# Output projection moved behind the attention loop, layernorm squares into their own buffer, rope queue of four

## The diff under test

It does three things. The groups of output-projection slices 0 and 1 leave the attention loop, and all four slices run in the loop over `fq` behind it. The layernorm's square writes its unused result into GS rather than TRASH, and its sum is kept under a buffer name of its own. The rope queue holds up to four entries rather than three.

```diff
     def ln_statsA(uid, idx, src_ap, src_bufs, sum_eng="vector"):
+        sb2 = b_stat2[idx]
...
         p.add("scalar", lambda e, s=src_ap, st=st: e.activation(
-            TRASH[:, :], s, AF.Square, accum_out=STAT[:, st + 1:st + 2]),
-            reads=src_bufs, writes=[sb, b_trash], tag="lnsq%s" % uid)
+            GS.bitcast(BF16)[:, :], s, AF.Square, accum_out=STAT[:, st + 1:st + 2]),
+            reads=src_bufs, writes=[sb2] + b_gs, tag="lnsq%s" % uid)
...
-        p.add("vector", stats, reads=[sb], writes=[sb], tag="lnstat%s" % uid)
+        p.add("vector", stats, reads=[sb, sb2], writes=[sb], tag="lnstat%s" % uid)
...
-                if len(pend) > 3:
+                if len(pend) > 4:
                     emit_rope(*pend.pop(0))
...
-    wo_slice_load(0)
-    wo_slice_load(1)
-    wo_pend = []
-
     for c in range(TCH):
...
-            if wo_pend:
-                wo_group(*wo_pend.pop(0))
...
-        if c % 2 == 1:
-            for wfq in (0, 1):
-                for wct in (c - 1, c):
-                    wo_pend.append((wfq, wct))
-
-    while wo_pend:
-        wo_group(*wo_pend.pop(0))
...
-    for fq in (2, 3):
+    for fq in range(4):
```

More of the change, by code:

```diff
@@ L257, in build_program @@
     b_stat = [Buf("stat%d" % i) for i in range(16)]
+    b_stat2 = [Buf("statq%d" % i) for i in range(16)]
     b_t2 = Buf("t2")
```

## The program it belongs to

```python
xn = layernorm(x)
# linear attention, 16 heads of 128, 4 key/value heads
q, k = rope(xn @ Wq.T), rope(xn @ Wk.T); v = xn @ Wv.T
qf, kf = elu(q) + 1, elu(k) + 1
state = cumsum(kf[:, None] * v[None, :]); z = cumsum(kf)
attn = (qf @ state / (qf @ z + 1e-6)) @ Wo.T
# 8 experts (top 2) of 1408, and a shared expert of 5632
h = silu(xn @ w_gate[e]) * (xn @ w_up[e])
routed = sum_e combine[:, e] * (h @ w_down[e])
shared = sigmoid(xn @ gate_w) * ((silu(xn @ sw_gate) * (xn @ sw_up)) @ sw_down)
out = x + attn + routed + shared
```

## Baseline

| what | value |
|---|---|
| median of 3 runs | 3653.17 us (3650.98 to 4257.11) |
| profiled execution, its own time | 3652.15 us |
| its span | 3650.5 us |
| PE busy | 3325.3 us (91%) |
| DVE, ACT, POOL busy | 755.5, 386.4, 398.4 us |
| L875, L889, L927 in the chain that ended last | 25% each |

### One profiled run, no edit

How to read it: one execution, slowest core, us unless ns; L and a number is a source line. 1 busy time by engine, 2 the same in 40 slices (tenths; PEclk the granted TensorE clock), 3 DMA queues, 4 the chain that set the end, 5 groups by cost and what they waited for, 6 DMA issues and landing times.

```text
span 3650.5 us, 39135 instructions; the slowest of 8 cores (3637.2 to 3650.5 us)
## 1 busy us (share of the span) xinstructions
PE 3325.3 (91%) x15536; PEld 1558.4 (43%) x15536; DVE 755.5 (21%) x1526; ACT 386.4 (11%) x709; POOL 398.4 (11%) x365
## 2 busy tenths in 40 slices
PE   3577976559999999999999999999999999999998
PEld 2543323324444444444444444444444444444443
DVE  3433533321011021110201102011120110211102
ACT  3322422210000000000000000000000000000000
POOL 0000100000111101111011110111111111011110
PEclk9568986679999999999999999999999999999999
DMA  4043631014786667666676666767668676686764
GB/s 153 35 52 35 64 47 24 1 26 56 74 105 78 64 92 72 76 78 62 91 73 76 81 60 90 76 72 84 59 87 80 68 84 63 87 81 65 85 65 124
DMA packets 678657, 259.68 MB, mean 71 GB/s; under 512 B 596688, under 2 KB 674896, under 8 KB 675408
## 3 DMA queue, kind: packets, MB, share of 16 engines
q0 software_dynamic: 674448, 231.83, 57.9%
q1 hardware_dynamic: 2880, 16.98, 1.3%
q10 hardware_dynamic: 1152, 8.39, 0.7%
HBM read 480.58 MB, written 8.39 MB: 134 GB/s over the span
## 4 chain that ended last, share of the span: by engine, by line
PE 89%; DVE 3%; DMA 2%; ACT 2%; issue 2%; DVEq 1%; ACTq 1%; SPq 0%; POOLq 0%
PE ps L875 25%; PE ps L927 25%; PE ps L889 25%; PE ps L443 3%; PE ps L655 2%; PE ps L470 2%; PE ps L775 2%; PE ps L519 2%; PE ps L354 1%; DMA WA<-wqT 1%; PE ps L702 1%; DMA U<-woT 1%; ACT A L718 0%; DVE STAT L300 0%; DVEq L120 0%
## 5 line engine op out<-in xcount | busy, mean ns | idle before, releaser
L875 PE MATMUL ps<-XN,WA 128*128 128x512 bf16 x4224 | 957.1, 380 | 1.7 <-DMA WA<-wg 1.7
L889 PE MATMUL ps<-XN,WA 128*128 128x512 bf16 x4224 | 954.8, 379 | 0.0
L927 PE MATMUL ps<-U,A 128*128 128x512 bf16 x4224 | 913.6, 379 | 11.3 <-DVE A L904 11.3
L927 PEld LDWEIGHTS ps<-U,A 128*128 128x128 bf16 x4224 | 412.4, 98 | 512.4 <-issue 16.9
L875 PEld LDWEIGHTS ps<-XN,WA 128*128 128x128 bf16 x4224 | 413.8, 98 | 501.6 <-issue 4.8
L889 PEld LDWEIGHTS ps<-XN,WA 128*128 128x128 bf16 x4224 | 413.3, 98 | 498.4
L904 DVE TENSOR_TENSOR A<-GS,ps 128x512 bf16<-128x512 f32 x264 | 181.5, 687 | 1645.9 <-PE ps L889 1645.9
L900 ACT ACTIVATE GS<-ps 128x512 f32<-128x512 f32 x264 | 157.6, 597 | 2506.0 <-PE ps L875 2506.0
L945 DVE SCALAR_TENSOR_TENSOR OA<-ps,CMB,OA 128x512 f32<-128x512 f32 x256 | 180.5, 747 | 441.9 <-PE ps L927 441.9
L277 POOL DMA_DIRECT2D WA<-wg x88 | 100.5, 1142 | 860.2 <-PE ps L875 817.6
L443 PE MATMUL ps<-XN,WA 128*128 128x512 bf16 x640 | 148.3, 388 | 2.4 <-DMA WA<-wqT 2.4
(11 more groups left out here) (120 smaller groups left out, 1193.4 us busy)
## 6 DMA issues: line engine op xcount, KB each, us to landing
WA<-wg POOLq DMA_DIRECT2D x88, 512.0 KB, 6.8
WA<-wu POOLq DMA_DIRECT2D x88, 512.0 KB, 6.3
U<-wd POOLq DMA_DIRECT2D x32, 1408.0 KB, 11.0
WA<-swg POOLq DMA_DIRECT2D x44, 512.0 KB, 8.0
WA<-swu POOLq DMA_DIRECT2D x44, 512.0 KB, 8.7
U<-swd POOLq DMA_DIRECT2D x16, 1408.0 KB, 10.9
WA<-x_prefix ACTq DMA_DIRECT2D x8, 1024.0 KB, 4.8
OA<-x_main SPq DMA_DIRECT2D x8, 1024.0 KB, 20.1
```

The costliest lines, as they stand in the source:

```text
L875: ins = e.matmul(PS[bg][:, :], WA[:, gbase + ic * 128: gbase + (ic + 1) * 128], XN[:, ic * NT + tt * 512: ic * NT + tt * 512 + 512], start ...
L889: ins = e.matmul(PS[bu][:, :], WA[:, ubase + ic * 128: ubase + (ic + 1) * 128], XN[:, ic * NT + tt * 512: ic * NT + tt * 512 + 512], start ...
L927: ins = e.matmul(PS[pair[kk]][:, :], A1[:, i * NT + ct * 128: i * NT + ct * 128 + 128], UB[:, dbase + i * 512: dbase + (i + 1) * 512], sta ...
```

## Forecast, written ahead of the run

TensorE's in-order queue was taken as the bound. The move's 54 us less, layernorm's 7 us less and the ropes' 12 us more made 49 us less; 3 us taken back for a late load left 46: 3607 us, range 3590 to 3628.

## Timing with the edit

Change in run time: -1.5%.

The changed kernel took 3596.75 us (median of 10 runs) against 3654.23 us before (10 runs). The ratio is 0.9854 with a 95% interval of 0.9838 to 0.9869: 1.5% faster.

What follows compares the result with a forecast made beforehand.

Steps and rivals of the forecast that it cites:

- the main part: Attention loop and output projection: moving the groups behind the loop cuts 269.3 us to 215 us, 54 us less.
- a late load: Output projection behind the loop: slice 2's load ends late and takes back 3 us.
- A group in the loop hides nothing and costs over 6 us; behind the loop it costs 3.6 us: Output-projection groups: 6.8 us each inside the attention loop with nothing hidden, 3.6 us each behind it.
- what the four slices cost behind the loop: Output projection behind the attention loop: 57.3 us for each 16 groups, plus 3 us for the clock and 3 us for loading.
- the clock's rise: Start of the output projection behind the loop: the granted clock must rise again from 0.50, 3 us more.
- The loop itself: Attention loop without output-projection groups: 8 chunks of 19.4 us, 155 us.
- the stretch before: Kernel before, from the loop's start (551.7) to the start of the last two slices (821.0): 269.3 us.
- Without the groups each chunk takes 19.3 us: Attention loop: a chunk without output-projection groups took 19.3 us, and the bare chunks were forecast at 19.4 us each.
- the fear that bare chunks become slower when nothing holds the clock up: Attention loop: bare chunks cost 27 us, not 19.3; with rope tails 3660 us; no chance of its own given.
- The load of the third slice, 24.4 us, falls away: Output projection: slice 2 loads under slice 1, so the 24.4 us of its load falls away.
- Layernorm gains 7 us: Layernorm: the square no longer waits for VectorE's sum; normalisation moves up some 0.9 us in 8 rounds, 7 us less.
- The longer rope queue costs 12 us: Ends of three projections: one more rope after the last product, 4.1 us apart, 12 us more.

## Looking back

### Why the prediction was right

It said 3607 us, in a range of 3590 to 3628 us; the kernel took 3596.75 us, 1.5% less than before. The direction and the parts were right; the gain was forecast at 46 us and came to 55 us, because that of the main part was put 5 us too small and the cost of the longer queue 2 to 3 us too large.

- **The main cause is the move of the 16 output-projection groups behind the attention loop.** With that alone changed, the kernel took 3594 us against 3650 us, 56 us less. The forecast had 51 us for it (54, less 3 for a late load).
- **A group in the loop hides nothing and costs over 6 us; behind the loop it costs 3.6 us:** this was right. The reason, which the forecast didn't give, is mostly TensorE's clock. Attention leaves TensorE half idle, and the granted clock in it was 0.50. A single group of 16 products began at that level (1.2 GHz), and 9 to 14 of them went by before the clock rose (an estimate from 0.43 and 0.216 us for each): 5.3 to 6.4 us, where the one group in twelve that found the clock at 1.00 took 3.6 us. With the groups left in the loop, but four in a row, four took 16.4 to 16.9 us and the kernel 3626 us. Each single group also waited for ScalarE to finish the four heads ahead of it, 25.3 us in twelve waits; bundled, it was 6.0 us in three.
- **Where the 56 us come from.** On core 2, the slowest of before, the stretch from the end of the value projection to the end of the last slice went from 324.7 to 266.7 us with the move alone, 58.0 us less; the mean of the eight cores is 54.9 us, and the kernel's time says 56. In that core's rows: the twelve groups' own products took 66.3 us rather than 12 x 3.45 = 41.4 us, 24.9 us. The waits around them, by the three pairs of chunks that hold them (65.8, 62.4 and 64.3 us) less six bare chunks and the products: 192.5 - 115.8 - 66.3 = 10.4 us. The standstill for the third slice and the rise of the clock behind it: 15.7 + 2.0 = 17.7 us; a kernel without that load got 17 us faster. The last four groups: 20.1 us from 785.2 to 805.3, less 13.8 us, makes 6.3 us, and 1.2 us in which the first of them waited for ScalarE. From this 2.6 us go off for the rise of the clock that is still paid once (113.0 us for 512 products, 110.4 us at 3.45 us for 16). The sum is 57.9 us.
- **The step that was mis-sized: what the four slices cost behind the loop.** The forecast took 57.3 us for each half, 3 us for the clock's rise, and 3 us for a late load of the third slice, 120.6 us. But 57.3 us already held one rise of the clock: with no standstill ahead of them the same 256 products took 55.25 us. No load was late either, and all 512 products took 113.0 us in one piece. That is 7.6 us too much. The loop itself was put at 155 us and took 153.5 us. In the other direction, the stretch before was read 1.9 us too long: it was counted from 551.7 us, but the value projection ended at 553.6 us.
- **Without the groups each chunk takes 19.3 us:** this held, and the fear that bare chunks become slower when nothing holds the clock up did not come true: 19.2 to 19.3 us for each, at 0.50. A higher clock gives such a chunk nothing that shows: in the kernel before, the heads of the first chunk took 16.5 us at a granted clock of 0.62, and those of the second 16.4 us at 0.50.
- **The load of the third slice, 24.4 us, falls away:** it did, but PE stood still for only 15.7 us of it, and its removal gave 17 us.
- **Layernorm gains 7 us:** this was right: 0.9 us in each of eight rounds, and 6.9 us at the end of the value projection by the traces; two kernels' times differ by 8 us.
- **The longer rope queue costs 12 us:** this was right in kind and a little large: with the queue back at three the changed kernel took 3586 us, some 10 us less, but only 8.7 us of that lie in the three projections; the clock's earlier rise behind the loop gave 1.4 us. The forecast took a full rope of 4.1 us for each of the three; the prefix and the query projection lost only 2.3 and 2.5 us, the key projection 3.9 us.

### What to carry to other kernels

Filling gaps of a stage that waits on other engines with single short groups of products can be a loss, as here, where TensorE runs at the low clock: most of the filler is paid at half rate, and it joins the waits. Put such work in one long piece where nothing waits, or at least four groups in a row; look at the granted clock of the filler's own window, not at the mean of the stage. A deeper software queue is only worth its place if something waits for room in it; its tail is paid at every end of the loop.

### What the hardware showed

Sixteen identical products took 3.6, 5.3 or 6.4 us in the same loop, with granted clocks of 1.00, 0.68 and 0.56 in their windows: the price of such a group is set by where in it the clock rises. The 16 heads of an attention chunk took 16.4 us at a granted clock of 0.50 and 16.5 us where it was 0.62: these small products, with waits between them, gained nothing from the higher clock. The DMA engines were busier in the second case (a share of 0.67, not 0.19), so a small gain could be hidden.
